# Attention and ternary feed-forward on eight cores: the first two token groups in another order, with the value weights loaded by feature halves

## The diff under test

For the first two groups the order is written out by hand. All four pieces of the key weights are loaded first. The value weights come as two halves by feature, once the second group's last tokens have landed. TensorE makes the four key products of group 0 one after another, transposes group 1, makes three of its key products, and then takes the values of group 0 as eight products of half the features, first all tokens of the first half, with the last key product of group 1 between the halves. The values of group 1 follow, with the transposes of group 2 between. ScalarE's and VectorE's lists follow that order, and so does the queue of loads and stores. From group 2 on the loop is as before. No absolute-value tile is loaded or summed in groups 0 and 1; groups 2 to 9 take five each, and groups 10 to 15 four.

```diff
--- before.py
+++ after.py
@@ -84,6 +84,12 @@
         run.append(run[-1] + w)
     return [total * b // run[-1] - total * a // run[-1] for a, b in zip(run, run[1:])]
 
+
+
+VHALF = [(0, sub, half) for half in range(2) for sub in range(4)] + [(1, sub, half) for sub in range(4) for half in range(2)]
+
+
+GABS = [range(0)] * 2 + [range(5 * i, 5 * i + 5) for i in range(8)] + [range(40 + 4 * i, 44 + 4 * i) for i in range(6)]
 
 QUOTA = [0] * J0 + deal(256, J0, J1) + deal(sum(SIZE) - 256, J1, J2) + [0] * (NPER - J2)
 PER_OF = [j for j, m in enumerate(QUOTA) for _ in range(m)]
@@ -235,7 +241,7 @@
     q_bk = S("q_bk")
     q_ind = S("q_ind")
     q_wk = [S(f"q_wk{i}") for i in range(4)]
-    q_wv = S("q_wv")
+    q_wv = [S("q_wv0"), S("q_wv1")]
     q_wq = S("q_wq")
 
     q_x = [S(f"q_x{i}") for i in range(4)]
@@ -335,7 +341,7 @@
     def kv_over(e):
 
         e.wait_ge(s_k, NK)
-        e.wait_ge(s_v, 4 * NG)
+        e.wait_ge(s_v, 4 * NG + 8)
         e.wait_ge(s_xn, 4 * NG)
         e.wait_ge(s_tr, 4 * NG)
         e.wait_ge(s_xo, NG)
@@ -377,7 +383,7 @@
 
         def store_v(g, j):
             c = 4 * g + 2 * j
-            e.wait_ge(s_vev, 8 * g + 4 * j + 4)
+            e.wait_ge(s_vev, 8 * g + 4 * j + 4 if g else 6 + 2 * j)
             e.dma_start(out=V_dram.rearrange("q p (c v) -> p q c v", v=128)[:, :, c:c + 2, :],
                         in_=Vst[j][:].rearrange("p (q c v) -> p q c v", q=8, c=2)).then_inc(q_vo[j], 16)
 
@@ -394,7 +400,21 @@
         e.dma_start(out=lnwc[:], in_=lnw_i).then_inc(q_const, 16)
         e.dma_start(out=lnbc[:], in_=lnb_i).then_inc(q_const, 16)
         e.dma_start(out=masks[:], in_=mask_i).then_inc(q_const, 16)
-        for g in range(NG):
+        for p in range(4):
+            store_k(0, p)
+        for sub in range(4):
+            load_x(2, sub)
+        load_tab(2)
+        for p in range(4):
+            store_k(1, p)
+        for j in range(2):
+            store_v(0, j)
+        for sub in range(4):
+            load_x(3, sub)
+        load_tab(3)
+        for j in range(2):
+            store_v(1, j)
+        for g in range(2, NG):
             store_k(g, 0)
             if g + 2 < NG:
                 load_x(g + 2, 0)
@@ -461,10 +481,12 @@
         for p in range(4):
             e.dma_start(out=wsv(Wk_sb)[:, :, 256 * p:256 * (p + 1)],
                         in_=wv(Wk_p)[:, :, 256 * p:256 * (p + 1)]).then_inc(q_wk[p], 16)
-            if p == 0:
-                e.dma_start(out=wsv(Wv_sb), in_=wv(Wv)).then_inc(q_wv, 16)
         e.memset(ones_f[:], 1.0)
         e.memset(ones_b[:], 1.0).then_inc(s_const, 1)
+        e.wait_ge(q_x[3], 16 * 2)
+        for h in range(2):
+            e.dma_start(out=wsv(Wv_sb)[:, :, 512 * h:512 * (h + 1)],
+                        in_=wv(Wv)[:, :, 512 * h:512 * (h + 1)]).then_inc(q_wv[h], 16)
 
         def load_g(j):
             if j >= 2:
@@ -479,7 +501,7 @@
                           in_=xnT[g % 2][:].rearrange("p (f s t) -> p f s t", f=8, s=4)[:, :, :, 0:32]).then_inc(s_xo, 1)
             if g == 2:
                 e.dma_start(out=wsv(Wq_sb), in_=wv(Wq_p)).then_inc(q_wq, 16)
-            for j in range(4 * g, 4 * g + 4):
+            for j in GABS[g]:
                 load_g(j)
         q_over(e)
 
@@ -572,11 +594,7 @@
             mm.then_inc(s_k, 1)
 
         def project_v(g, sub):
-            v = 4 * g + sub
-            if v == 0:
-                e.wait_ge(q_wv, 16)
-            if v:
-                e.wait_ge(s_vev, 2 * v)
+            e.wait_ge(s_vev, 2 * (4 * g + sub))
             for fc in range(8):
                 for half, bank in ((0, v0), (1, v1)):
                     mm = e.matmul(bank[:], xnT[g % 2][:, fc * 512 + sub * 128:fc * 512 + (sub + 1) * 128],
@@ -593,20 +611,53 @@
             e.matmul(bank[:], ind[:, 512 + 128 * p:512 + 128 * (p + 1)], sq[u % 2][:, 512:1024],
                      start=False, stop=(p == 3)).then_inc(s_ind, 1)
 
+        def project_v_half(i):
+
+            g, sub, half = VHALF[i]
+            if g == 0 and sub == 0:
+                e.wait_ge(q_wv[half], 16)
+            if i >= 2:
+                e.wait_ge(s_vev, i - 1)
+            for fc in range(8):
+                mm = e.matmul((v0, v1)[i % 2][:], xnT[g][:, fc * 512 + sub * 128:fc * 512 + (sub + 1) * 128],
+                              Wv_sb[:, fc * D + 512 * half:fc * D + 512 * (half + 1)], start=(fc == 0), stop=(fc == 7))
+            mm.then_inc(s_v, 1)
+
         for sub in range(4):
             transpose_x(0, sub)
-        for g in range(NG):
+        for p in range(4):
+            project_k(0, p)
+            if p:
+                norms(p - 1, ku)
+        for sub in range(4):
+            transpose_x(1, sub)
+        project_k(1, 0)
+        norms(3, ku)
+        project_k(1, 1)
+        e.wait_ge(s_uk, 2)
+        norms(4, ku)
+        project_k(1, 2)
+        norms(5, ku)
+        for i in range(4):
+            project_v_half(i)
+        project_k(1, 3)
+        norms(6, ku)
+        for i in range(4, 8):
+            project_v_half(i)
+        for sub in range(4):
+            project_v_half(8 + 2 * sub)
+            project_v_half(9 + 2 * sub)
+            transpose_x(2, sub)
+        for g in range(2, NG):
             more = g + 1 < NG
             project_k(g, 0)
             project_v(g, 0)
-            if g:
-                norms(4 * g - 1, ku)
+            norms(4 * g - 1, ku)
             project_k(g, 1)
             if more:
                 transpose_x(g + 1, 0)
             project_v(g, 1)
-            if g:
-                e.wait_ge(s_uk, 2 * g)
+            e.wait_ge(s_uk, 2 * g)
             norms(4 * g, ku)
             if more:
                 transpose_x(g + 1, 1)
@@ -846,8 +897,7 @@
                              bias=bias[:, 2 * p + ab:2 * p + ab + 1]).then_inc(s_kev, 1)
 
         def copy_v(g, sub):
-            v = 4 * g + sub
-            e.wait_ge(s_v, v + 1)
+            e.wait_ge(s_v, 4 * g + sub + 9)
             if sub % 2 == 0 and g >= 1:
                 e.wait_ge(q_vo[sub // 2], 16 * g)
             for half, bank in ((0, v0), (1, v1)):
@@ -855,6 +905,15 @@
                 e.copy(out=dst[:, 4 * half:4 * half + 4, sub % 2, :],
                        in_=bank[:].rearrange("p (q d) -> p q d", q=4)).then_inc(s_vev, 1)
 
+        def copy_v_half(i):
+            g, sub, half = VHALF[i]
+            e.wait_ge(s_v, i + 1)
+            if g and half == 0 and sub % 2 == 0:
+                e.wait_ge(q_vo[sub // 2], 16)
+            dst = Vst[sub // 2][:].rearrange("p (q c d) -> p q c d", q=8, c=2)
+            e.copy(out=dst[:, 4 * half:4 * half + 4, sub % 2, :],
+                   in_=(v0, v1)[i % 2][:].rearrange("p (q d) -> p q d", q=4)).then_inc(s_vev, 1)
+
         def gabs(j):
             e.wait_ge(q_g[j % 2], 16 * (j // 2 + 1))
             if j:
@@ -865,7 +924,25 @@
         for sub in range(4):
             copy_x(0, sub)
         e.wait_ge(q_bk, 16)
-        for g in range(NG):
+        for p in range(3):
+            copy_qk(p, p, (kA, kB), bkc)
+        rstd(1)
+        copy_qk(3, 3, (kA, kB), bkc)
+        for sub in range(4):
+            copy_x(1, sub)
+        for p in range(3):
+            copy_qk(4 + p, p, (kA, kB), bkc)
+        for i in range(4):
+            copy_v_half(i)
+        copy_qk(7, 3, (kA, kB), bkc)
+        for i in range(4, 8):
+            copy_v_half(i)
+        rstd(2)
+        for sub in range(4):
+            copy_v_half(8 + 2 * sub)
+            copy_v_half(9 + 2 * sub)
+            copy_x(2, sub)
+        for g in range(2, NG):
             more = g + 1 < NG
             copy_qk(4 * g, 0, (kA, kB), bkc)
             if more:
@@ -877,18 +954,19 @@
             copy_v(g, 1)
             if more:
                 copy_x(g + 1, 1)
-            gabs(4 * g)
-            gabs(4 * g + 1)
+            gabs(GABS[g][0])
+            gabs(GABS[g][1])
             copy_qk(4 * g + 2, 2, (kA, kB), bkc)
             if more:
                 copy_x(g + 1, 2)
             copy_v(g, 2)
             if more:
                 copy_x(g + 1, 3)
-            gabs(4 * g + 2)
+            gabs(GABS[g][2])
             copy_qk(4 * g + 3, 3, (kA, kB), bkc)
             copy_v(g, 3)
-            gabs(4 * g + 3)
+            for j in GABS[g][3:]:
+                gabs(j)
         for s in range(4):
             for p in range(4):
                 u = NK + 4 * s + p
@@ -1049,13 +1127,26 @@
         stats(0)
         for sub in range(4):
             normalise(0, sub)
-        for g in range(NG):
+        for p in range(3):
+            rotate_k(0, p)
+        stats(1)
+        for sub in range(4):
+            normalise(1, sub)
+            if sub == 1:
+                rotate_k(0, 3)
+        rotate_k(1, 0)
+        max_k(0)
+        for p in range(1, 4):
+            rotate_k(1, p)
+        stats(2)
+        for sub in range(4):
+            normalise(2, sub)
+        for g in range(2, NG):
             more = g + 1 < NG
             if more:
                 stats(g + 1)
```

(3 more changed lines are left out.)

## The computation

```python
# x: (2, 8192, 1024), 16 heads of 64, feed-forward width 4096
xn = layernorm(x)
Q, K, V = xn @ Wq + bq, xn @ Wk + bk, xn @ Wv + bv
Q, K = rope_pair(Q, K)                      # over the whole model width, even and odd features
attn = softmax(causal(Q @ K.T) / 8)         # per head
s = (attn @ V) @ Wo + bo
h = layernorm(gelu(xn @ absmean(W_fc).T)) * ln_w + ln_b   # absmean: ternary weights, threshold from mean |W|
y = x + s * silu(h @ absmean(W_proj).T)
```

## Baseline

| | |
|---|---|
| Time, median of 3 runs | 2065.36 us (2060.51 to 2149.93) |
| The profiled execution's own time | 2063.44 us |
| Its span, slowest core | 2061.9 us |
| Cores, least to most | 2044.2 to 2061.9 us |
| TensorE busy | 1922.2 us (93%) |
| ScalarE busy | 1527.9 us (74%) |
| VectorE busy | 1043.6 us (51%) |
| TensorE busy from 200 to 400 us | 193.61 us of 200 |
| TensorE busy from 30 to 40 us | 0.00 us of 10, granted clock 0.50 |
| Bytes moved by the DMA engines, 200 to 400 us | 231 GB/s, busy share 0.76 |

### Its profile

The page is one execution under the profiler, slowest core; times in us unless marked ns, Lnnn a source line. Parts: engine busy times, 40 slices in busy tenths (PEclk is TensorE's granted clock), DMA queues, the critical chain, the costliest instruction groups (busy, mean ns, idle before and its releaser), DMA issues.

```text
span 2061.9 us, 45607 instructions; the slowest of 8 cores (2044.2 to 2061.9 us)
## 1 busy us (share of the span) xinstructions
PE 1922.2 (93%) x16068; PEld 733.7 (36%) x16068; DVE 1043.6 (51%) x2068; ACT 1527.9 (74%) x1768; POOL 120.3 (6%) x178
## 2 busy tenths in 40 slices
PE   3999999999989999958999999999999999999995
PEld 1444444444433444423333333323332333232232
DVE  3565656657477888814666652443333332322225
ACT  1545555555524555566999999999999999999993
POOL 1101010110000000010000000000000000000000
PEclk8999999999999999978999999999999999999998
DMA  9898777776534666661434433433324433343221
GB/s 228 219 256 224 218 220 239 242 230 215 168 124 131 205 197 206 201 144 59 108 94 114 114 105 92 119 113 104 105 87 122 113 98 94 110 113 104 72 84 62
DMA packets 153635, 301.63 MB, mean 146 GB/s; under 512 B 16452, under 2 KB 69700, under 8 KB 150856
## 3 DMA queue, kind: packets, MB, share of 16 engines
q1 hardware_dynamic: 123208, 205.91, 34.2%
q0 software_dynamic: 30208, 92.81, 16.8%
HBM read 248.32 MB, written 58.74 MB: 149 GB/s over the span
## 4 chain that ended last, share of the span: by engine, by line
PE 60%; ACT 15%; DMA 9%; issue 7%; DVE 6%; ACTq 0%; DVEq 0%; POOL 0%; SPq 0%; POOLq 0%
ACT Pb L942 13%; PE psS L699 11%; PE pb L667 11%; PE pb L722 9%; PE pb L769 9%; DMA gt<-WfT 6%; PE pb L582 5%; PE psS L554 4%; PE pb L735 4%; PE pb L751 2%; DMA hcol<-h_dram 1%; DVE bst L965 1%; PE psS L570 1%; ACT kab L845 1%; DVE pa L991 1%
## 5 line engine op out<-in xcount | busy, mean ns | idle before, releaser
L942 ACT ACTIVATE Pb<-psS,bias 128x1024 bf16<-128x1024 f32 (+1 forms) x1056 | 1070.8, 1115 | 55.6 <-PE psS L701 53.4
L699 PE MATMUL psS<-Q_sb,Kr 64*128 64x512 bf16 (+11 forms) x1280 | 404.8, 344 | 32.8 <-ACT Pb L942 30.0
L701 PE MATMUL psS<-Q_sb,Kr 64*128 64x512 bf16 (+11 forms) x1280 | 407.9, 347 | 0.0
L722 PE MATMUL pb<-Pb,Vr 128*32 128x512 bf16 (+12 forms) x5120 | 328.3, 346 | 1.8 <-DVE ua L1165 1.7
L769 PE MATMUL pb<-Tp,hcol 128*128 128x512 fp8e4 x1024 | 301.9, 386 | 10.8 <-DMA hcol<-h_dram 10.8
L699 PEld LDWEIGHTS psS<-Q_sb,Kr 64*128 64x128 bf16 x1280 | 103.5, 93 | 450.9 <-issue 450.7
L582 PE MATMUL pb<-Wv_sb,xnT 128*128 128x512 bf16 x1024 | 235.2, 383 | 17.6 <-DMA Wv_sb<-Wv 17.6
L1275 DVE TENSOR_TENSOR Pb<-Pb,masks 128x128 bf16<-128x128 bf16 (+1 forms) x288 | 60.2, 215 | 354.7 <-ACT Pb L942 352.3
L554 PE MATMUL psS<-xnT,Wk_sb 128*128 128x512 bf16 x1024 | 231.4, 379 | 3.8 <-ACT kab L845 2.3
L667 PE MATMUL pb<-xoT,wft 128*128 128x512 bf16 x1024 | 226.3, 379 | 0.1
L735 PE MATMUL pb<-Pb,ones_b 128*32 128x512 bf16 (+13 forms) x2560 | 209.8, 341 | 0.0
(11 more groups left out here) (123 smaller groups left out, 1735.4 us busy)
## 6 DMA issues: line engine op xcount, KB each, us to landing
Kr<-K_dram SPq DMA_DIRECT2D x160, 256.0 KB, 3.0
Vr<-V_dram SPq DMA_DIRECT2D x160, 256.0 KB, 3.7
xt<-x_kv SPq DMA_DIRECT2D x64, 512.0 KB, 6.8
tab<-tabk SPq DMA_DIRECT2D x16, 1024.0 KB, 7.7
gt<-WfT POOLq DMA_DIRECT2D x32, 512.0 KB, 9.1
K_dram<-kr SPq DMA_DIRECT2D x64, 256.0 KB, 4.5
V_dram<-Vst SPq DMA_DIRECT2D x32, 512.0 KB, 7.8
gt<-WpT POOLq DMA_DIRECT2D x32, 512.0 KB, 6.8
```

The source lines that it names most:

```text
L699: e.matmul(b[:, off:off + width], Kr[0:64, k0:k0 + 128], Q_sb[0:64, qc + q0:qc + q0 + width], start=True, stop=True, skip_group_check=True)
L701: mm = e.matmul(b[:, 512 + off:512 + off + width], Kr[64:128, k0:k0 + 128], Q_sb[64:128, qc + q0:qc + q0 + width], start=True, stop=True, ...
L722: e.matmul(cv[c:c + 32, q0:q0 + width], Vr[:, v0_ + c:v0_ + c + 32], P[:, 512 * h + off:512 * h + off + width], start=first, stop=last, ti ...
L942: e.activation(out=Pb[n % NP][:].rearrange("p (h t) -> p h t", h=2)[:, :, 0:w], in_=psS[n % 2][:].rearrange("p (h t) -> p h t", h=2)[:, :, ...
```

## On the chip

New time over old: 1.0123, so slower.

| | before | changed |
|---|---|---|
| Median of 4 runs, us | 2064.41 | 2091.41 |
| Ratio, 95% interval | | 1.0123 [1.0064, 1.0183] |
| The same kernel timed again: median of 4 runs, ratio | | 2077.87, 1.0082 [1.0061, 1.0103] |
| The profiled execution's own time, us | 2063.44 | 2100.56 |
| Cores of it, least to most, us | 2044.2 to 2061.9 | 2065.2 to 2099.0 |

The change made the kernel slower by 0.8 to 1.2%, 17 to 25 us. The medians hold a run in which a whole die ran at a lower clock; the ratios leave such runs out.

What follows compares the result with a forecast made beforehand. TensorE's order was taken to bound the first two groups: the 17.56 us wait goes, most returns waiting for group 1's tokens, and group 2 starts at about 104, some 4 us earlier, giving 2060 us, range 2049 to 2068.

Steps and rivals of the forecast that it cites:

- The value weights' wait goes away: First two groups, TensorE: the 17.56 us wait for the value weights is removed, as they are first needed after seven key products.
- Most of it comes back as a wait for group 1's normalised tokens: Before group 1's first key product, near 54 us: most of the 17.56 us returns as a wait for its tokens.
- the first term of the sum: Group 0's key products: three take 3 x 3.6 + 3 x 1.5 us, the third copied at about 37 us.
- The rest of the sum: Group 1's first key product near 54 us to group 2's start at about 104, some 4 us ahead of 108.36.
- Key products at the slower clock: First two groups: new gaps lower the clock, five key products take 2 us more each; group 2 6 us late, 2070 us.
- The absolute-value tiles stay hidden: Loads moved behind put half a megabyte more on eight later groups, expected to stay hidden.
- From group 2 on all is as before: From group 2's first product TensorE is nearly always busy; a microsecond won ahead of it is one at the end.

## Afterwards

### Why the prediction was wrong

The forecast was 2060 us, no measurable change or a little faster, in a range of 2049 to 2068. The kernel took 0.8 to 1.2% more than before. Groups are the sixteen groups of 512 tokens, counted from 0, and a group starts at ScalarE's first key copy in it; lengths and starts of groups are means over the eight cores unless a core is named. **The main cause has two parts, both made by the new order. Group 2 starts 8.3 us later (118.6 for 110.3), since group 1's statistics stand in VectorE's list behind a rotation that waits for late key products. And group 2 itself lasts about 6 to 8 us longer (39.9 and 41.6 for 33.9), since the load of the query weights now comes too close ahead of the absolute-value tiles on the same queue.**

Moving the statistics one place earlier brought the start from 118.7 to 113.3 us, and the ratio to the kernel before to 1.0060. Issuing the query weights in group 4 instead of group 2 brought group 2's length from 41.6 to 31.4 us, but made group 4 longer (39.7 us for 32.5 and 34.5), and the whole gained nothing: 1.0087. With the statistics earlier and the query weights in group 1, where no tile is behind them, group 3 began at 144.2 us, against 144.3 in the kernel before, and the ratio was 1.0039, where the unedited changed kernel beside it had 1.0082. So the two edits together won back about 9 of 17 us; the other 8 are open, as said at the end of this section.

- **The value weights' wait goes away: right.** TensorE's 17.56 us for them were gone, and none came in their place for that transfer.
- **Most of it comes back as a wait for group 1's normalised tokens: right in mechanism, too small.** The prediction put the third key product's copy at about 37 us, group 1's statistics behind the third rotation and ending near 45, and group 1's first key product near 54. On the slowest core the copy ended at 45.1, the statistics at 53.4, and the product began at 63.38. Of these 9.4 us, 8.0 are the first term of the sum, three key products at 3.6 us with 1.5 us each for the copy. The first took 5.68 and the third 6.53 us, 5.0 us over two at 3.61; between them TensorE waited 2.79 us for the indicator matrix, which the norms need and which is loaded behind group 1's tokens, and 1.16 us for the third piece of the key weights. On the slowest core of the kernel before neither transfer was waited for; TensorE was then waiting for the value weights. The rest of the sum held nearly: from group 1's first key product to group 2's it had 50 us (54 to 104), and 52.3 us were measured, 1.7 of the difference in the first product, which took 5.35 us.
- **Key products at the slower clock: named as the strongest way to a longer time, and part of what happened.** The prediction priced five of them at 2 us each and the whole at 2070 us. On the slowest core three of the first five were slow, 6.7 us in all over 3.61 each. The granted clock was 0.51 from 36 to 43 us and from 53 to 66 us, where TensorE had waited before, and 1.00 between; a key product took 6.53 us in the first of these stretches and 3.61 us at 1.00. But the kernel before has slow products too: its first key product took 3.61 us on the slowest core, from which the forecast took its price, and 4.99 to 5.71 us on five of the others, and its first value product was slow on all eight. So the clock alone is not the difference.
- **The absolute-value tiles stay hidden: right of their move, wrong of their place on the queue.** The prediction looked at half a megabyte more in eight groups. That costs next to nothing: moved in the kernel before, the tiles left the time at 1.0000 [0.9984, 1.0016] of it. What it put at nothing, without a reason, is the neighbour on the queue. GpSimd issues the query weights, 2 MB as stored, once group 2's last tokens are transposed and copied, and the next tile behind them was summed about 27 us later, where a tile's median landing in the changed kernel was 8.9 us after its issue. Nearly the same 27.7 us stand in the kernel before, on its slowest core, from 102.05 to 129.75, but ScalarE waited only 0.38 us of them on that core (4.50 us on core 3), since the transposes ended some 9 us ahead of group 2's first key product. The new order ends them 1.4 us ahead of it, so ScalarE, which needs the tile some 12 us after its first key copy, stood 11.01 us for it and TensorE 8.70 us for the key copy behind it. With the tiles put back at four a group and the order kept, the wait was 13.62 us: it is the order that makes it, not the tiles' move.
- **From group 2 on all is as before: wrong by that wait; nearly right after it.** Groups 3 to 9 took 1.6 us more in a second profile of the changed kernel. In the first profile, of a slower execution, they took 9.6 us more. That is not the price of the fifth tile: with the tiles moved in the kernel before, these groups took only 1.4 us more.

VectorE runs its list in order, whatever is ready: tokens landed at 29.96 us and their statistics started at 48.57. The Trainium skill, "Perfetto Trace Analysis", section "Tensor Engine Instruction (MATMUL, LD_WEIGHTS)", says that VectorE, ScalarE and GpSimd are strictly first in, first out. The trace agrees.

The late tile reads the same way. The Trainium skill, "DMA: Bandwidth & Descriptors", section "Two DMAs through the same engine are not ordered", says that the descriptors of one queue of one DMA engine start in order, though a later one may complete before an earlier one has finished writing. The trace agrees as far as it goes: with the query weights ahead the tile was summed 27 us after their issue, and with them issued two groups later it was there by 131.55 us, 16 us after its own issue at 115.61.

What stays open: with both waits removed the ratio was still 1.0039 [1.0015, 1.0063], 8 us. The profile of that kernel accounts for 3.2 us over the kernel before, as a mean of the cores' ends (2055.0 for 2051.8), but it is of its fastest execution; in the other five this mean was 2057.9 to 2059.9 us. Whether those pay more in transfers from group 3 on, as the first profile of the changed kernel did, was not shown. Loading the indicator matrix ahead of group 1's tokens was not tried.

### What to carry to other kernels

A long wait often hides others: before counting it as won, list what each engine would wait for next, down to the small transfers behind it, and price the products at the clock that the new gaps leave. When a stage's order changes, check each transfer that is issued at an event of that order: a large load tied to it can land in front of a small one that is needed soon. And in a list that runs in order, work whose input comes from memory should stand ahead of work whose input another engine has yet to make.

### What was not expected of the hardware

Cores and executions of one kernel at nearly the same clock differ by what they wait for transfers. In groups 3 to 9 of the changed kernel's first profile, core 0 took 223.9 us at a granted clock of 0.979 over its span, and core 6 took 244.9 us at 0.975. From 155 to 400 us ScalarE waited for absolute-value tiles as the waits show, first on core 0 and then on core 6 (engine, line, waited for: us in total, times, longest):

```profile
ACT gjunk L921 <- DMA gt<-WfT: 3.3, 4, 2.0
```

```profile
ACT gjunk L921 <- DMA gt<-WfT: 19.3, 9, 3.6
```

In the second profile these groups took 227.0 us at most. A single profile can show a loss in such a stage that the change does not have.
